# Output products placed between the third group's solve steps, and attention units whose probabilities are turned one unit later

## The chip, the cores and the metric

The kernel runs on one core of one Trainium2 chip. The metric is the device time of one execution, in microseconds (us). TensorE is called PE here, its weight loads PEld, VectorE DVE, ScalarE ACT, GpSimd POOL, and SP is the engine that issues the transfers (DMAs).

## What is computed

A decoder block with the layer norm behind each part, on x of 16 sequences x 64 tokens x 256, float32:

```
x = layernorm(x + A(x)); x = layernorm(x + B(x, ctx)); x = layernorm(x + F(x))
A: a gated delta rule with 12 heads (keys of 128, values of 32): q, k, v = short convolutions of x @ W,
   S = S*exp(g); delta = (v - k@S)*beta; S += k outer delta; o = q@S; norm and gate o; o @ Wo
B: self and cross attention, 16 query heads in 8 groups, heads of 128. q and k are layer-normed, inputs are
   rounded to fp8 by scales, the joined heads are rounded to fp8 and multiplied by wproj
F: 8 experts, the best 2 of them taken by a router, and a shared expert with a gate
```

## The kernel before

The kernel is three stages, each engine with a program of its own, written out by hand in the order in which it runs. Engines wait for each other through semaphores (`wait_ge`). An instruction that waits holds back all that stands behind it on its engine. The token matrix is 8 tiles of 128 tokens. Most matrices are held as a high and a low float16 part, so that one product is three matmuls (`split_mm`).

**The first stage** (`stage1`, up to 354.65 us) works in three groups of four heads. The recurrence is turned into triangular solves within each sequence. DVE inverts 32x32 blocks (`eliminate`, 62 instructions for a group, handed out in portions by `advance`). The inverse goes through DRAM to another layout (`inverse_out`, `inverse_in` on SP). PE then runs for each group the steps `solve(g, k, j)` for k = 0, 1, 2 and the token halves j = 0, 1, and `read_out(g, j)`. Each of them is 64 small matmuls. Between them ACT and DVE copy the result to where the next step reads it: `first`, `first_low`, `second`, `third`. Then ACT squares (`square_out`), DVE sums (`mean_square`), POOL takes the power -1/2 (`rms`), and DVE scales and gates (`gated`). PE turns the result (`on_turn`), and ACT and DVE cut it to a high and a low part (`on_high`, `on_low`), by half j of group g: index i = 2g + j. When all six are there, `output(i)` multiplies by Wo for two tiles each, i = 0 to 3, 18 matmuls a piece. `residual(i)` adds x and takes mean and variance on DVE. POOL makes the factors for four tiles at a time (`deviation`), and DVE normalises twice, once for the following attention's input (`twice_normalised`) and once for x (`normalise`). `turn_x`, `affine_x`, `by_input` and `quant_x` bring the first tile to fp8.

`keep_running(n)` issues n matmuls of 128x512 on PE whose result nobody reads.

Beside this, the engines prepare the 16 chunks of attention weights (`cut`): a load on SP, for most a mean on DVE (`cut.mean`) and a subtraction on POOL (`cut.center`) or both on ACT (`cut_average`, `cut_center`), the high part on ACT (`cut_high`) and the low part on DVE or POOL (`low_step`). These instructions stand between the steps of the solves on the same queues. All engines finish the first stage before the second begins.

**The second stage** (in `stage23`) has 32 attention units, four for each tile of 128 tokens: two of self attention (unit number mod 4 = 0, 1), two of cross attention (2, 3). The engines run `unit(l, n, m, te)`, in which three units overlap: unit n has its scores and softmax, the unit ahead m = n + 1 has its projections (`chunk(m, c)` for q, q, k and v), norms (`mean_square`, `inv_dev`, `scale`), transposes (`turn`) and `affine`, and the unit before l = n - 1 has its products with the values (`values`) and their rounding to fp8 (`quant_values`). In every unit with n mod 4 = 1 the tile before, te, is multiplied by wproj (`project`, 32 matmuls) and added to x (`tile_sums`, `tile_out`). Units 0 to 7 carry preparations, units 8 to 30 also cut the expert weights (`up_high` on ACT, `up_low` on POOL). The softmax of unit n runs: `scores` on PE, `spread` on DVE, exponential on ACT, `inv_sum` (a sum and a reciprocal) on DVE, the product on POOL (line 2262), the transposes `turn_p` on PE, the copy `copy_p` on ACT. The transposed probabilities and the product of `project` share one PSUM bank, `ptb`.

**The third stage** is the experts; the change does not reach beyond its first instructions.

## Time and profile before

| | us |
|---|---|
| median of 3 runs (858.68 to 863.58) | 863.07 |
| profiled execution | 861.65 |
| its span on the core | 859.9 |
| PE busy in the span | 731.1 (85%) |
| DVE busy | 656.9 (76%) |
| ACT busy | 508.7 (59%) |
| POOL busy | 411.8 (48%) |

The span runs from the first to the last instruction on the core, and the execution's time has 1.75 us around it. Times of instructions below are counted from the start of the span. A row of the timeline gives start, duration, engine, line and operation, the written and read tensors, the shape and the number of instructions; in brackets stands how long the engine sat idle before it, and what released it. A row of the windows gives, for a stretch of time, what each engine was busy, and then the granted PE clock as a share of full speed: 1.00 is 2.4 GHz and 0.50 is 1.2 GHz.

### The profile page before, as it was taken

To read this page: it belongs to the slowest core of one execution; us is meant where nothing else is said; L and a number is where in the kernel's file an instruction comes from. 1 tells how busy PE (TensorE), PEld (TensorE's weight loads), DVE (VectorE), ACT (ScalarE), POOL (GpSimd) and SP (SyncE) were. 2 spreads that over 40 slices of the span, in tenths; PEclk is the share of its full clock that TensorE was granted. 3 is DMA by queue.
4 is the path that set the end of the run, shared out by engine and by line. 5 is a ranking of instruction groups with operands and counts; after the bars stand their busy time and mean duration, and the time that the engine had idled before them with its cause. 6 is when DMAs were issued, how large, how long until landed. Compare 5 with 4: busy or idle time off the path is not lost.

```text
span 859.9 us, 19160 instructions
## 1 busy us (share of the span) xinstructions
PE 731.1 (85%) x6974; PEld 486.8 (57%) x6974; DVE 656.9 (76%) x1251; ACT 508.7 (59%) x1521; POOL 411.8 (48%) x452
## 2 busy tenths in 40 slices
PE   3699788788786996477889999999999879999996
PEld 1255355455564664244556665656565647777775
DVE  4979799587879948679998889898989884544343
ACT  4499666544459465577767768686877632422221
POOL 1844363354453365566746666676667681000000
PEclk9999899988898759699999999999999989999999
DMA  6021101510292500212500000000003000000000
GB/s 207 5 72 20 35 10 20 96 20 14 61 290 67 157 26 1 98 51 89 213 1 2 2 0 1 0 0 0 1 1 106 1 1 2 7 7 13 6 7 13
DMA packets 59271, 36.98 MB, mean 43 GB/s; under 512 B 41184, under 2 KB 50240, under 8 KB 59200
## 3 DMA queue, kind: packets, MB, share of 16 engines
q1 hardware_dynamic: 59200, 36.03, 15.2%
q8 instruction: 45, 0.74, 0.4%
q14 instruction: 26, 0.21, 0.1%
HBM read 30.99 MB, written 5.03 MB: 42 GB/s over the span
## 4 chain that ended last, share of the span: by engine, by line
PE 32%; DVE 12%; ACT 5%; POOL 4%; issue 4%; DVEq 0%; POOLq 0%; ACTq 0%
POOL rq L2244 3%; DVE qn L2344 3%; PE ptb L1955 3%; PE ptb L2042 3%; PE scb L2042 2%; PE scb L1925 2%; PE pjB L1900 2%; PE pv L1945 2%; PE pjC L1914 2%; PE vb L1900 2%; PE pjC L1900 2%; PE pjA L2017 2%; PE pjC L2017 2%; PE pjA L1900 2%; ACT sq L2100 2%
## 5 line engine op out<-in xcount | busy, mean ns | idle before, releaser
L2244 POOL TENSOR_TENSOR rq<-rq,mhalf 128x4 f32<-128x4 f32 x96 | 107.0, 1114 | 7.5
L1210 POOL TENSOR_TENSOR acc<-acc,far 128x488 f32<-128x488 f32 x54 | 58.0, 1076 | 101.2 <-DVE acc L1361 101.1
L1361 DVE SCALAR_TENSOR_TENSOR acc<-ring,cw,acc 128x504 f32<-128x504 f32 x108 | 79.1, 734 | 21.3 <-ACT far L999 19.9
L719 PE MATMUL ring<-region 128*128 128x512 f16 (+1 forms) x156 | 54.1, 362 | 25.4 <-DVE acc L1361 13.9
L998 ACT ACTIVATE acc<-ring,cw 128x512 f32<-128x512 f32 x54 | 36.9, 684 | 57.3 <-PE ring L721 56.5
L2305 POOL TENSOR_TENSOR gs_xq<-gs_xq,spare 128x1 f32<-128x1 f32 x8 | 1.5, 192 | 123.3 <-DVE gs_xq L2498 123.3
L2243 POOL TENSOR_TENSOR rq<-ms,epsw 128x4 f32<-128x4 f32 x96 | 22.7, 236 | 75.3 <-ACT sq L2100 74.6
L720 PE MATMUL ring<-region 128*128 128x512 f16 (+1 forms) x156 | 54.0, 360 | 0.0
L721 PE MATMUL ring<-region 128*128 128x512 f16 (+1 forms) x156 | 53.9, 360 | 0.0
L2114 ACT ACTIVATE qT<-pjA,prm 128x512 f32<-128x512 f32 x32 | 24.9, 778 | 42.3 <-PE pjA L1914 42.3
L2479 DVE SCALAR_TENSOR_TENSOR region<-pjC,gs_xq 128x176 f32<-128x176 f32 (+1 forms) x40 | 16.0, 433 | 38.9 <-ACT gs_xq L2196 38.5
L2196 ACT ACTIVATE gs_xq<-pjA 128x352 f32<-128x352 f32 x24 | 11.1, 464 | 57.1 <-PE pjC L2017 57.1
L2262 POOL TENSOR_TENSOR sc<-sc,rc 128x512 f32<-128x512 f32 x32 | 33.4, 1044 | 20.6 <-DVE rc L2365 20.6
L1900 PE MATMUL pjA<-region,gs_xq 128*128 128x512 f16 x128 | 35.3, 401 | 9.2 <-PEq L596 9.2
L1406 DVE TENSOR_TENSOR Yt<-gs_xq,Ue 128x31 f32<-128x31 f32 (+15 forms) x93 | 41.6, 447 | 1.9
L880 PE MATMUL small<-woh 128*128 128x512 f16 x118 | 38.6, 477 | 4.8 <-DVE qe L1430 4.8
L2100 ACT ACTIVATE sq<-pjB 128x128 f32<-128x128 f32 x128 | 33.8, 282 | 14.9 <-PE pjB L1900 14.9
L1410 DVE TENSOR_TENSOR gs_xq<-gs_xq,Yt 128x31 f32<-128x31 f32 (+15 forms) x93 | 39.8, 428 | 2.1
L719 PEld LDWEIGHTS ring<-region 128*128 128x128 f16 x156 | 17.2, 110 | 42.2 <-issue 26.6
L1925 PEld LDWEIGHTS scb<-kT,qT 128*64 128x64 f32 x1024 | 32.4, 138 | 15.1 <-ACT kT L2114 9.2
L2375 DVE TENSOR_TENSOR cat<-pv,rsm 128x512 bf16<-128x512 f32 x64 | 40.8, 680 | 0.0
L2479 DVE SCALAR_TENSOR_TENSOR region<-vb,gs_xq 128x176 f32<-128x176 f32 (+1 forms) x40 | 16.1, 432 | 31.7 <-ACT gs_xq L2196 31.6
(348 smaller groups left out, 2298.4 us busy)
## 6 DMA issues: line engine op xcount, KB each, us to landing
region<-in_w SPq DMA_DIRECT2D x8, 512.0 KB, 4.8
region<-in_wproj SPq DMA_DIRECT2D x8, 512.0 KB, 5.8
region<-in_wu SPq DMA_DIRECT2D x4, 704.0 KB, 6.6
gs_xq<-in_w SPq DMA_DIRECT2D x4, 640.0 KB, 5.7
kq<-in_w SPq DMA_DIRECT2D x4, 512.0 KB, 7.8
region<-in_wd SPq DMA_DIRECT2D x4, 512.0 KB, 5.6
ud_dram<-region SPq DMA_DIRECT2D x48, 32.0 KB, 1.7
Ue<-ud_dram SPq DMA_DIRECT2D x3, 512.0 KB, 3.3
```

What stands on the lines that cost most here:

```text
L719: pe.matmul(out, stat_h, mov_h, start=start, stop=False)
L720: pe.matmul(out, stat_h, mov_l, start=False, stop=False)
L721: return pe.matmul(out, stat_l, mov_h, start=False, stop=stop)
L1210: pool.tensor_tensor(a[:, :, 3:], a[:, :, 3:], f[:, :, 0:T - 3], ALU.add).then_inc(summed, 1)
L1361: i = v.scalar_tensor_tensor(dst, src, cw[:, c, 3 - tap:4 - tap], dst, ALU.mult, ALU.add)
L1406: last = ch.mark(v.tensor_tensor(y, Yn[:, 0:n, s:s + 1].broadcast_to([P, n, m]), Ue[:, s:s + 1, s + 1:].broadcast_to([P, n, m]), ALU.mult))
L1900: i = pe.matmul(chunk_bank(c)[:], x, w, start=j == 0, stop=j == len(terms) - 1)
L1925: i = pe.matmul(scb[h * T:(h + 1) * T, g * P + b * T:g * P + (b + 1) * T], qT[:, q, g, b, h, :], kT[:, q, g, s], start=True, stop=True)
L2042: i = pe.matmul(yb[t.parity][:, 0:D], a[:, q, c], w[:, b, :], start=b == 0 and x == 0, stop=b == NB3 - 1 and x == 2)
L2100: i = act.activation(sq[:, c, h], pj[c][:, h * P:(h + 1) * P], ACT.Square, scale=P ** -0.5, accum_out=ms[:, c, h:h + 1])
L2244: pool.tensor_tensor(rq[:, c], rq[:, c], mhalf[:], ALU.pow).then_inc(rq_done.sem, 1)
L2375: i = v.tensor_tensor(cat[:, 8 * u:8 * u + 8, b * T:(b + 1) * T], pv[b][:].rearrange("p (h s) -> p h s", s=T), over(rsm[:, 8 * u:8 * u + 8 ...
```

## The change

In the first stage, on PE, `output` becomes `output(i, tt, groups)`: one tile, and the products of groups 0 and 1 apart from those of group 2. The first ones are issued between the solve steps of the third group, the others after `on_turn(4)` and `on_turn(5)`. The fillers change with them. Two of the turned halves and the last output get PSUM banks of their own. The factors of the double normalisation are made for two tiles at a time, and the chunks' steps are placed anew on ACT, DVE and POOL.

In the second stage `turn_p` and `copy_p` of a unit move into the next one: on PE behind that unit's scores, on ACT behind its first `mean_square`. `project` goes behind `values`; on DVE the third `scale` goes ahead of `inv_sum`, and `tile_sums` behind `quant_values`. The turn that comes next after a product in `ptb` waits for `tile_sums`; it is now that of the unit with n mod 4 = 1, issued in the unit behind it. `quant_values` waits only for the first eight matmuls of `project` where it waited for all.

```diff
 PE, first stage
-        order += [("n2", 2)] + [("on", i) for i in range(6)] + \
-                 [("out", i) for i in range(4)]
+        order += [("n2", 2)] + [("on", i) for i in range(4)] + [("out", i) for i in range(3)]
+        apart = {("on", 4): gram[1], ("on", 5): sol[1], ("out", 3): small}
...
+                def output(i, tt, groups):
+                    if tt == 0 and 0 in groups:
+                        pe.wait_ge(onl_done, 3 + i // 2)
+                        pe.wait_ge(s_wol, 1)
+                        claim(pe, "out", i)
+                    if 2 in groups:
+                        pe.wait_ge(onl_done, 5 + i // 2)
+                    out = bank("out", i)
+                    tok = slice((2 * i + tt) * P, (2 * i + tt + 1) * P)
+                    for g in groups:
+                        mm = split_mm(out[:, tt * D:(tt + 1) * D], onTh[:, g, tok], onTl[:, g, tok], woh[:, g, :],
+                                      wol[:, g, :], tt == 0 and g == 0, tt == 1 and g == NG - 1)
+                    if tt == 1 and 2 in groups:
+                        mm.then_inc(out_ready, 1)
...
                 keep_running(8)
                 n2_turn(2)
-                keep_running(12)
+                keep_running(6)
                 solve(1, 0, 0)
...
-                for k in range(3):
-                    for j in range(2):
-                        solve(2, k, j)
-                        keep_running(2)
+                solve(2, 0, 0)
+                keep_running(3)
+                solve(2, 0, 1)
+                keep_running(3)
+                solve(2, 1, 0)
+                output(0, 0, (0, 1))
+                solve(2, 1, 1)
+                output(0, 1, (0, 1))
+                solve(2, 2, 0)
+                output(1, 0, (0, 1))
+                solve(2, 2, 1)
+                output(1, 1, (0, 1))
                 read_out(2, 0)
-                keep_running(2)
+                output(2, 0, (0, 1))
                 read_out(2, 1)
-                keep_running(24)
+                output(2, 1, (0, 1))
+                keep_running(14)
+                output(3, 0, (0, 1))
+                output(3, 1, (0, 1))
                 on_turn(4)
-                keep_running(6)
+                for i in range(2):
+                    for tt in range(2):
+                        output(i, tt, (2,))
                 on_turn(5)
-                output(0)
-                output(1)
-                output(2)
-                output(3)
+                for i in range(2, 4):
+                    for tt in range(2):
+                        output(i, tt, (2,))
 ACT, first stage
                 cut_high(7)
+                cut_high(8)
                 cut_average(9)
                 third(2, 0)
                 cut_center(9)
                 third(2, 1)
                 cut_high(9)
+                cut_high(10)
+                cut_high(11)
                 square_out(2, 0)
                 square_out(2, 1)
-                cut_high(8)
-                cut_high(10)
                 cut_average(13)
+                on_high(4)
                 cut_center(13)
+                on_high(5)
                 cut_high(13)
-                on_high(4)
-                on_high(5)
-                cut_high(11)
                 cut_high(12)
-                for t in range(4):
-                    affine_x(t)
+                affine_x(0)
+                affine_x(1)
                 cut_high(14)
+                affine_x(2)
+                affine_x(3)
+                cut_high(15)
                 for t in range(4, NT):
                     affine_x(t)
-                cut_high(15)
 POOL, first stage
                 cut.center(pool, 12)
+                twice_deviation(0)
+                twice_deviation(1)
+                cut.center(pool, 14)
+                by_input(0)
+                twice_deviation(2)
+                twice_deviation(3)
+                deviation(0)
+                deviation(1)
                 cut.low_step(pool, 13)
-                deviation(0)
-                cut.center(pool, 14)
-                deviation(1)
-                by_input(0)
 DVE, first stage
-                advance(inv, 22)
+                advance(inv, 20)
                 second(1, 0)
-                advance(inv, 7)
+                advance(inv, 9)
                 second(1, 1)
...
                 on_low(2)
                 on_low(3)
+                cut.mean(v, 8)
                 cut.low_step(v, 4)
                 first_low(2, 0)
                 cut.low_step(v, 5)
                 first_low(2, 1)
                 cut.low_step(v, 6)
                 second(2, 0)
+                cut.mean(v, 10)
                 second(2, 1)
                 cut.low_step(v, 7)
-                cut.mean(v, 8)
-                cut.mean(v, 10)
+                cut.low_step(v, 8)
+                cut.mean(v, 12)
+                cut.low_step(v, 10)
                 mean_square(2, 0)
                 mean_square(2, 1)
-                cut.low_step(v, 8)
-                cut.mean(v, 12)
+                cut.low_step(v, 11)
                 gated(2, 0)
-                cut.low_step(v, 10)
+                on_low(4)
                 gated(2, 1)
-                on_low(4)
+                residual(0)
                 on_low(5)
+                twice_normalised(0)
+                residual(1)
+                residual(2)
+                twice_normalised(1)
+                residual(3)
                 cut.mean(v, 14)
-                residual(0)
-                residual(1)
-                cut.low_step(v, 11)
-                twice_normalised(0)
-                residual(2)
-                residual(3)
                 cut.low_step(v, 12)
-                twice_normalised(1)
                 quant_x(0)
+                twice_normalised(2)
+                twice_normalised(3)
                 normalise(0)
                 normalise(1)
 PE, second stage
+                    if n.off % UN == 1:
+                        yt_done.wait(pe, Tile(n.off // UN - 1, n.reg, 1), 1)
...
                         i = pe.matmul(ptb[:, 0:D], cat[:, h, :], wp[:, h, :], start=h == 0, stop=h == NH2 - 1)
+                        if h == NH2 // UN - 1:
+                            i.then_inc(cat_used.sem, 1)
...
                     if n is not None:
                         scores(n)
+                    if l is not None:
+                        turn_p(l)
                     if m is not None:
                         chunk(m, 1)
                         chunk(m, 2)
                         chunk(m, 3)
+                    if l is not None:
+                        values(l)
                     if te is not None:
                         project(te, l)
-                    if l is not None:
-                        values(l)
                     if m is not None:
                         turn(m, 0)
                         turn(m, 1)
                         turn(m, 2)
-                    if n is not None:
-                        turn_p(n, te)
 ACT, second stage
                         mean_square(m, 0)
+                    if l is not None:
+                        copy_p(l)
+                    if m is not None:
                         mean_square(m, 1)
...
-                    if n is not None:
-                        copy_p(n)
...
-                down_high(0)
                 x_high(0)
                 x_high(1)
+                copy_p(LAST.before())
+                down_high(0)
 DVE, second stage
-                        wp_ready.wait(v, Tile(l.off // UN - 1, l.reg, 1), 1)
+                        cat_used.wait(v, Tile(l.off // UN - 1, l.reg, 1), 1)
...
                         scale(m, 0)
                         scale(m, 1)
+                        scale(m, 2)
                     if n is not None:
                         inv_sum(n)
-                    if m is not None:
-                        scale(m, 2)
-                    if te is not None:
-                        tile_sums(te)
                     if l is not None:
                         quant_values(l)
                     if te is not None:
+                        tile_sums(te)
                         tile_out(te)
```

## Rows read from the trace of the kernel before

**Rows 1.** Windows: start:end and length, PE, PEld, DVE, ACT, POOL busy, clock, DMA.
```profile
447.67:672.40 224.73, 213.53 (x2078) 141.06 (x2077) 198.71 (x355) 166.60 (x702) 149.96 (x195) 1.00 0.03 11
```
**Rows 2.** Waits in that stretch: total us, times, longest us.
```profile
PE pjC L1914 <- DVE qn L2344: 10.0, 12, 0.9
...
DVE y L2405 <- PE ptb L1955: 8.9, 6, 1.5
```
**Rows 3.** Windows: one tile's four units, from scores to scores.
```profile
486.57:495.51 8.94, 8.09 (x81) 5.12 (x80) 8.46 (x15) 7.07 (x32) 6.53 (x8) 1.00 0.01 2
495.51:504.63 9.12, 8.08 (x81) 5.11 (x80) 8.47 (x15) 6.92 (x32) 6.50 (x8) 1.00 0.00 0
504.63:516.72 12.09, 12.06 (x117) 8.68 (x116) 9.90 (x21) 7.24 (x32) 7.12 (x10) 1.00 0.00 0
516.72:525.57 8.85, 8.74 (x84) 5.52 (x84) 7.79 (x14) 7.87 (x32) 6.16 (x8) 1.00 0.00 0
```
**Rows 4.** Timeline of DVE in the same tile.
```profile
491.36 0.69 DVE L2344 TENSOR_TENSOR qn<-pjB,rq 128x512 f32<-128x512 f32 x1 [0.24 <-POOL rq L2244]
...
492.68 0.20 DVE L2365 RECIPROCAL rc<-sm 128x8 f32<-128x8 f32 x1
...
494.77 1.01 DVE L400 TENSOR_SCALAR cat<-cat 128x1024 bf16<-128x1024 bf16 x1
...
515.39 0.43 DVE L400 TENSOR_SCALAR cat<-cat 128x1024 bf16<-128x1024 bf16 x1
```
**Rows 5.** Timeline of POOL beside it.
```profile
493.97 1.53 POOL L2280 TENSOR_TENSOR region<-region  x1
```
**Rows 6.** Timeline of PE and of ACT, end of the tile's projecting unit.
```profile
515.90 0.77 ACT L2114 ACTIVATE kT<-pjC,prm 128x512 f32<-128x512 f32 x1
...
515.23 0.60 PE L1935 MATMUL ptb<-identity,sc 128*128 128x128 f32 x4
515.66 1.03 PE L1900 MATMUL pjA<-region,gs_xq 128*128 128x512 f16 x4
516.72 1.15 PE L1925 MATMUL scb<-kT,qT 128*64 128x64 f32 x32
```
**Rows 7.** SP's timeline and its transfers: KB each, us from issue to landing.
```profile
237.68 0.88 SPq L671 DMA_DIRECT2D xf_xn<-yd_dram  x1
...
xf_xn<-yd_dram SPq DMA_DIRECT2D x1, 128.0 KB, 4.0
```
**Rows 8.** Timeline of PE, solve steps of the second and third group.
```profile
237.93 4.43 PE L880 MATMUL small<-woh 128*128 128x512 f16 x12
242.29 2.06 PE L844 MATMUL gram<-V,xf_xn 64*64 64x32 f32 x64
...
291.65 2.16 PE L844 MATMUL gram<-w,uo_ln 64*64 64x32 f32 x64 [0.97 <-DVE w L1419]
...
299.23 3.63 PE L844 MATMUL gram<-w,xf_xn 64*64 64x32 f32 x64
```
**Rows 9.** Windows by the clock: before and within group 2, group 3, outputs.
```profile
238.85:242.25 3.40, 3.40 (x9) 0.96 (x7) 3.07 (x11) 0.11 (x1) 3.21 (x2) 0.50 1.08 210
242.30:265.30 23.00, 21.02 (x535) 17.55 (x534) 18.60 (x40) 16.93 (x52) 8.23 (x6) 1.00 0.81 243
293.50:316.30 22.80, 22.80 (x337) 18.30 (x333) 9.87 (x15) 8.78 (x23) 8.60 (x4) 0.50 0.26 76
328.00:336.00 8.00, 8.00 (x72) 6.94 (x72) 6.32 (x14) 1.86 (x3) 2.86 (x3) 1.00 0.01 2
```
**Rows 10.** Timeline of DVE at group 2's step, `cut.mean`, first residual, and the end.
```profile
250.86 1.39 DVE L1425 TENSOR_TENSOR w<-V,gram 64x512 f32<-64x512 f32 x2 [3.22 <-PE gram L844]
...
279.40 1.21 DVE L275 TENSOR_REDUCE wmean<-far 128x8 f32<-128x1024 f32 x1
...
330.24 0.69 DVE L1462 SCALAR_TENSOR_TENSOR w<-ring,X 128x512 f32<-128x512 f32 x1 [0.38 <-PE ring L721]
...
352.02 2.35 DVE L336 SCALAR_TENSOR_TENSOR region<-kq,region 128x1024 f16<-128x1024 f32 x2
```

More of the change, by code:

```diff
@@ L42 @@
 BY_ACT = (0, 1, 2, 9, 13)
-HIGHS = (0, 1, 2, 3, 4, 5, 6, 7, 9, 8, 10, 13, 11, 12, 14, 15)
+HIGHS = (0, 1, 2, 3, 4, 5, 6, 7, 8, 9, 10, 11, 13, 12, 14, 15)
 class Tile:
@@ L565, in stage1 @@
                 order.append(("n2", s // 42))
-        order += [("n2", 2)] + [("on", i) for i in range(6)] + \
-                 [("out", i) for i in range(4)]
+        order += [("n2", 2)] + [("on", i) for i in range(4)] + [("out", i) for i in range(3)]
         place = {item: m for m, item in enumerate(order)}
         released = {"conv": conv_done, "v": v_copied, "gate": gs_done, "n2": n2t_copied, "on": onl_done, "out": res_done}
+        apart = {("on", 4): gram[1], ("on", 5): sol[1], ("out", 3): small}
         def bank(kind, k):
-            return ring[place[kind, k] % 3]
+            return apart[kind, k] if (kind, k) in apart else ring[place[kind, k] % 3]
         def claim(pe, kind, k):
+            if (kind, k) in apart:
+                return apart[kind, k]
             m = place[kind, k]
@@ L864, in on_turn @@
                     mm.then_inc(onT_ready, 1)
-                def output(i):
-                    pe.wait_ge(onl_done, 5 + i // 2)
-                    pe.wait_ge(s_wol, 1)
-                    out = claim(pe, "out", i)
-                    for tt in range(2):
-                        tok = slice((2 * i + tt) * P, (2 * i + tt + 1) * P)
-                        for g in range(NG):
-                            mm = split_mm(out[:, tt * D:(tt + 1) * D], onTh[:, g, tok], onTl[:, g, tok], woh[:, g, :],
-                                          wol[:, g, :], g == 0, g == NG - 1)
-                    mm.then_inc(out_ready, 1)
+                def output(i, tt, groups):
[12 more added lines that the diff above has]
+                        mm.then_inc(out_ready, 1)
                 def keep_running(n):
@@ L905, in turn_x @@
                         pe.wait_ge(cut.prm_loaded, 32)
-                        pe.wait_ge(on_done, 2 * NG)
                     if t >= 4:
@@ L1476, in twice_normalised @@
                 def twice_normalised(i):
-                    v.wait_ge(rs_done, 2 * i + 1)
-                    for t in range(4 * i, 4 * i + 4):
+                    v.wait_ge(rx_done, i + 1)
+                    for t in range(2 * i, 2 * i + 2):
                         v.tensor_scalar(xn[:, t], row(t), mv[:, t, 0:1], rx[:, t:t + 1], ALU.subtract,
@@ L1748, in stage23 @@
         x_done = sem("x2_done")
+        cat_used = sig("cat_used", 1)
         wu = cut.region[:, 0:NC3 * ew.size].bitcast(F16).rearrange("p (c l k n) -> p c l k n", c=NC3, l=2, k=KT)
@@ L1927, in scores, with turn_p @@
                     i.then_inc(sc_ready.sem, 1)
-                def turn_p(n, te):
+                def turn_p(n):
                     p_done.wait(pe, n, 1)
                     pt_used.wait(pe, n.before(), 1)
-                    if te is not None:
-                        yt_done.wait(pe, te, 1)
+                    if n.off % UN == 1:
+                        yt_done.wait(pe, Tile(n.off // UN - 1, n.reg, 1), 1)
                     for g in range(4):
@@ L2048, in _ @@
                     x_turn(t)
+                turn_p(LAST.before())
                 values(LAST.before())
@@ L2060, in front @@
                         if first and (t.off, c) == (0, 0):
-                            turn_p(LAST, None)
+                            turn_p(LAST)
                         if first and (t.off, c) == (0, 3):
@@ L2387, in unit @@
                         scale(m, 1)
+                        scale(m, 2)
                     if n is not None:
                         inv_sum(n)
-                    if m is not None:
-                        scale(m, 2)
-                    if te is not None:
-                        tile_sums(te)
                     if l is not None:
```

15 lines of the change are left out of this document (8 added, 7 removed).

## The prediction

> **What bounds the kernel now.** I read the windows by stage first, then the waits, then single units, and the timelines of what the change touches.
>
> The attention stretch of units 7 to 29 lasts 224.7 us at full clock, 9.8 us a unit. PE is busy for 213.5 us of it and DVE for 198.7 [rows 1]. Two waits stand out there: PE waits 10.0 us, in 12 units, for the third scaled product of DVE, and DVE waits 8.9 us, in 6 units, for `project` [rows 2]. The new order goes at both. The windows of one tile show who bounds each of its four units, 39.00 us together [rows 3]. In the first two, of 8.94 and 9.12 us, DVE is busy for 8.5, and in the first of them its only wait is 0.24 us [rows 4]: DVE bounds them, and PE's wait is the slack of the other engine. In the third, the projecting one, PE is busy for 12.06 of 12.09 us. In the fourth PE is busy for 8.74 of 8.85.
>
> In the first stage the chain goes from the inverse on DVE through the transfers to PE's solve steps, from there through ACT, POOL and DVE to the first residual at 330.24, and ends with DVE's last instruction at 354.37 [rows 10]. PE ran the second group's steps at a clock of 1.00 and most of the third group's at 0.50 [rows 9].
>
> **Attention units.** I lay out a tile anew.
>
> *The two units that DVE bounds.* The reciprocal starts at 492.68 and the first rounding step (L400) 2.09 us later, 0.80 us into POOL's cut of the expert weights, which started 1.29 us after the reciprocal [rows 4, 5]. L400 takes 1.01 us there and 0.43 us where POOL does nothing beside it [rows 4]: it was held up for 0.58 us, to 2.67 us after the reciprocal. In the new order the third scaled product no longer stands between them, about 0.6 us of DVE's time, so L400 comes 1.48 us after the reciprocal, still behind the start of POOL's cut (1.29), and waits for the same end: 1.19 us. The 0.6 us that were moved ahead are given back as waiting. DVE's unit is 8.94 less its wait of 0.24 plus 0.6, that is 9.3 us.
>
> *The projecting unit.* PE bounds it. One would think that `turn_p` only changes place. But the scores of the next unit start at 516.72, just behind ACT's third affine, which ends at 516.67 [rows 6]. ACT's three affines follow PE's transposes, and `turn_p` (0.43 us, from 515.23 to 515.66) lies in their shadow. Moved behind the scores it leaves the shadow: the scores come no earlier, and 0.45 us are added behind them. 12.09 becomes 12.55 us. DVE's wait for `project` goes, but DVE does not bound this unit.
>
> *The unit behind it.* It gets the same 0.45 us. Its `turn_p` also waits for `tile_sums`, which now stands behind a whole `quant_values` on DVE. DVE starts a unit about 4.3 us behind PE once DVE bounds the units before it (start of its work, two reductions and the first product, then PE's turns, affines and scores), and needs 9.3 + 0.5 us to the sum: 14.1 us after the projecting unit's start. PE gets there at 12.55 + 1.1 for the scores = 13.65. The wait is some 0.4 us, and behind it on PE stand all chunks of the unit, and on ACT two of the three mean squares. 8.85 + 0.45 + 0.4, less a wait of PE that goes, is 9.45 us.
>
> A tile is 9.3 + 9.3 + 12.55 + 9.45 = 40.6 us against 39.0. Over the 22 units from 8 on (5.5 tiles) that is **+8.8 us**. Units 0 to 7 have no expert cut on POOL, and I leave them at no change. The bounds: without the longer hold-up and without the wait for the sum a tile is 8.7 + 8.7 + 12.55 + 9.05 = 39.0, no change; if PE's wait goes in full, -10.0 [rows 2]; if L400 is held up for a whole cut of 1.53 us [rows 5] in three units of each tile, some +14.
>
> **First stage, second group.** The filler in front of `solve(1,0,0)` goes from 12 to 6 matmuls. Twelve took from 237.93 to 242.29 [rows 8]. The last transfer of the inverse was issued at 237.68 and landed 4.0 us later, at 241.7 [rows 7], so the step can start only 0.6 us earlier. Six fillers end near 239.6 (four at full clock, then 0.43 us each, from eight in 3.4 us), and PE then stands idle for 2.1 us. The clock was 0.50 here, and came back only after the fillers had kept PE busy for 3.40 us of 3.40 [rows 9]. I take it that it now does not come back. What steps with a few fillers do at that level is seen in the third group: five periods in 22.8 us at 0.50, 4.55 us each, with 3.63 us for a step where the full clock takes 2.06 [rows 8, 9]. The third step then ends at 241.7 + 2 x 4.55 + 3.63 = 254.4. DVE waits for it in the middle of the inverse now until 250.86 [rows 10], hence +3.6 us. Two instructions of the inverse that were done before this wait are now behind it: +0.8. After the turns of the first group's halves, the densest work there, I let the clock return, with 0.3 us of further waiting: **+4.7 us** for the inverse, and everything behind it moves along. Bounds: -0.6 if the clock is back at once. If it stays low, four later steps and their fillers lose 2 us each, less what the inverse covers: about +9.8.
>
> A rule of the Trainium skill speaks for less. *TensorE: Matmul & The Clock Gate*, under "What's actually happening", has it that the idle state is the throttled one and that a busy PE releases the throttle. By that rule the clock would be back soon after the first slow step, and the sum 872.9 (below). The trace disagrees with its simple form: PE was busy for 22.80 us of 22.80 at 0.50 [rows 9].
>
> **First stage, third group.** The `cut.mean` placed before `first_low(2,0)` costs 1.4 us with its small second instruction [rows 10]. PE waited for that copy for 0.97 us [rows 8], has 0.5 us more filler, and so now waits 1.8 us. In the trace the clock fell after the wait of 0.97, so I take it as low again. A piece of `output` is six matmuls of 256 columns: 0.11 us each at full clock (72 in 8.0 us), 0.22 at half, 1.3 us in place of 0.9 for two fillers [rows 9]. With the later start and half a clock the last `read_out` ends at 319.9 where it ended at 316.4. Then come 1.3 us of output, 14 fillers in 4.6, 1.3 of output: `on_turn(4)` starts at 327.1. Turn, high part and low part take 0.6 each, `gated(2,1)` 1.4, and the first residual starts at 330.3, as now. It needs only half the turned products, and that just pays for what was placed ahead. Behind it DVE has 24.1 us now. The new order adds `on_low(5)` (0.6) and waits for the two-tile factors and for POOL's input of the first tile, which stands behind a `center` whose mean comes late: 25.6 us. **+1.5 us**. Bounds: if the clock holds, a step and its output take 2.7 us, the last `read_out` ends near 308.6, POOL's two powers in sequence then limit, and the first residual is at 318.5: -10.3. Above, +4.
>
> **Sum.** 861.65 for the profiled execution, of which 859.9 is its span, + 4.7 + 1.5 + 8.8 = **876.6 us**. The median of the runs, 863.07, is 1.4 us above that execution, less than the spread of the runs.
>
> **Rivals.**
> *The clock returns at once* in the second group. For it: dense work brought it back at 242.3. Against it: the 22.8 us. Its steps add 1.0, not 4.7: 872.9.
> *No hold-up on DVE.* L400 slips in ahead of POOL's cut (0.2 us decide), and the sum is in time. The stage stays at 39.0 a tile: 867.9. Against it: POOL had nothing between its two operations.
> *The clock holds in the third group*, -10.3 in place of +1.5: 864.8. For it: outputs are denser than fillers. Against it: the longer wait right before.
> *Faster.* Both waits of rows 2 were worth what they show: PE's 10.0 us go because `scale(2)` comes first, and the third group keeps the clock (-10.3). With 0 in the second group that is 841.4, with the slow second group 846.1, with the low clock in the third 857.9. It decides the sign if DVE can follow PE at 8.7 us a unit or less. Rows 3 speak against it.
> *The second group stays slow to its end*, +9.8: 881.7.
>
> **Numbers.** Chances: forecast 0.34, clock back at once 0.16, no hold-up 0.14, clock holds in the third group 0.11, faster 0.17, slow to the end 0.08. A change under 1%, 8.6 us, can't be told from none. Slower (above 871.7): forecast, slow to the end, half of the clock's return, 0.50. Faster (below 854.4): 0.17, its cases lying around that bound. Same: 0.33. The range is 857 to 883; it leaves out the faster cases. The forecast's own range, from the bounds of its terms, is 871 to 883.
>
> **What would show it.** A tile of 40.6 us in the windows; L400 near 1.6 us in the first two units; PE waiting for `y` at `turn_p`, 0.4 us a tile; scores that still start on ACT's kT. In the first stage a clock of 0.50 after 242, DVE's wait for the third step at 8 us or more, and again 0.50 from the third group's second step. A tile below 39 us, or a clock of 1.00 up to the last `read_out`, would make the prediction wrong.

## The result, and the profile after

The changed kernel takes **877.53 us** (median of four runs, 874.61 to 884.78) beside 863.33 for the kernel before (its three runs and a fourth of 866.08): a ratio of 1.018 (95% interval 1.013 to 1.023). It is slower by more than the noise; whether by more than 2% is not settled. The profiled execution is the fastest of the four, 874.61 us with a span of 872.8. Against the profiled execution before (861.65) that is +12.96 us: +5.1 in the first stage (its boundary on DVE moves from 354.7 to 359.8), -0.7 from there to the scores of unit 7, +6.4 in units 7 to 29, +2.1 behind them.

**Attention units.** The windows of the changed kernel: the stretch that answers to [rows 1], then the tile that answers to [rows 3], whose projecting unit is the third.

```profile
452.10:683.18 231.08, 215.52 (x2076) 141.46 (x2077) 213.88 (x353) 169.96 (x703) 151.54 (x194) 1.00 0.03 10
...
491.74:500.85 9.11, 8.14 (x81) 5.17 (x81) 8.87 (x15) 7.11 (x31) 6.50 (x9) 1.00 0.01 2
500.85:510.07 9.22, 8.14 (x80) 5.17 (x80) 8.80 (x15) 6.94 (x31) 6.48 (x9) 1.00 0.00 0
510.07:522.60 12.53, 12.23 (x117) 8.64 (x117) 12.15 (x19) 7.83 (x32) 8.20 (x10) 1.00 0.00 0
522.60:531.92 9.32, 8.91 (x84) 5.52 (x84) 7.34 (x16) 7.70 (x32) 5.39 (x10) 1.00 0.00 0
```

That is a tile of 40.18 us, where it was 39.0; counted from the unit ahead of them (9.46 us) it is 40.32. The tiles of the stretch take 40.0 to 40.3 us, those of the kernel before 38.8 to 39.0. PE's work per tile grew by less than 0.5 us; DVE's grew by 2.6 us. All of that is the first rounding step L400, whose mean went from 808 to 1506 ns (four a tile, 2.8 us):

```profile
L400 DVE TENSOR_SCALAR cat<-cat 128x1024 bf16<-128x1024 bf16 x24 | 36.1, 1506 | 0.8
```

DVE's timeline, changed kernel:

```profile
499.68 0.20 DVE L2401 RECIPROCAL rc<-sm 128x8 f32<-128x8 f32 x1
499.80 1.24 DVE L2411 TENSOR_TENSOR cat<-pv,rsm 128x512 bf16<-128x512 f32 x2
501.07 1.70 DVE L400 TENSOR_SCALAR cat<-cat 128x1024 bf16<-128x1024 bf16 x1
```

and POOL beside it:

```profile
499.96 1.04 POOL L2298 TENSOR_TENSOR sc<-sc,rc 128x512 f32<-128x512 f32 x1 [1.63 <-DVE rc L2401]
500.96 1.52 POOL L2316 TENSOR_TENSOR region<-region  x1
```

L400 starts 1.39 us after the reciprocal (2.09 before, [rows 4]) and ends 3.09 us after it (3.10 before). It is held from its start to 0.29 us past the end of POOL's cut: all of the 0.7 us that were moved away come back as waiting. POOL's 1.63 us of waiting ahead of the product matter below.

The projecting unit ends on ACT, as before: the next scores wait for the third affine (`kT`). PE's timeline has it, and then the waits of PE between 452 and 684 (total us, times, longest us):

```profile
522.60 1.15 PE L1956 MATMUL scb<-kT,qT 128*64 128x64 f32 x32 [0.30 <-ACT kT L2148]
...
PE pjA L1945 <- DVE qn L2380: 8.5, 10, 1.0
PE scb L1956 <- ACT kT L2148: 3.6, 14, 0.3
PE pjC L1945 <- DVE qn L2380: 1.2, 2, 0.6
PE ptb L1966 <- DVE y L2439: 1.0, 4, 0.3
```

PE's wait for DVE's products has not gone: 8.5 + 1.2 us, where it was 10.0 [rows 2]. DVE's wait for `project`, 8.9 us before, has.

**First stage.** DVE's timeline in the changed kernel; the first line answers to the step of the second group in [rows 10], the last is DVE's end:

```profile
249.12 1.38 DVE L1455 TENSOR_TENSOR w<-V,gram 64x512 f32<-64x512 f32 x2 [3.36 <-PE gram L848]
...
289.90 3.04 DVE L333 SCALAR_TENSOR_TENSOR region<-acc,prm,region 128x512 f16<-128x512 f32 x2
...
332.38 0.68 DVE L1492 SCALAR_TENSOR_TENSOR w<-ring,X 128x512 f32<-128x512 f32 x1
...
342.81 3.05 DVE L333 SCALAR_TENSOR_TENSOR region<-acc,prm,region 128x512 f16<-128x512 f32 x2
348.07 0.43 DVE L400 TENSOR_SCALAR gs_xq<-gs_xq 128x1024 bf16<-128x1024 bf16 x1 [2.22 <-POOL gs_xq L1275]
...
352.72 4.48 DVE L1514 TENSOR_SCALAR X<-w,mv,rs 128x256 f32<-128x256 f32 x8 [0.38 <-POOL rs L1269]
357.12 2.35 DVE L336 SCALAR_TENSOR_TENSOR region<-kq,region 128x1024 f16<-128x1024 f32 x2
```

POOL's operations in three of those places:

```profile
290.07 2.33 POOL L283 TENSOR_TENSOR region<-region,wmean 128x1024 f32<-128x1024 f32 x1 [3.16 <-DVE wmean L277]
...
342.98 2.33 POOL L283 TENSOR_TENSOR kq<-kq,wmean 128x1024 f32<-128x1024 f32 x1 [4.26 <-DVE wmean L277]
...
353.97 2.11 POOL L329 TENSOR_TENSOR region<-far,region 128x1024 f16<-128x1024 f32 x1
```

A low step takes 1.4 us where POOL is idle, and 3.04 and 3.05 here, where POOL's centering of 2.33 us starts 0.17 us after it. The normalisation took 2.7 us and takes 4.48 beside POOL's low step. Each is another 1.6 to 1.8 us of holding up; the first comes from the mean moved forward, which sets off POOL's centering at once. PE's timeline has the wait for DVE's copy behind that low step:

```profile
241.49 2.05 PE L848 MATMUL gram<-V,xf_xn 64*64 64x32 f32 x64 [1.02 <-DMA xf_xn<-yd_dram]
...
293.82 3.62 PE L848 MATMUL gram<-w,uo_ln 64*64 64x32 f32 x64 [3.74 <-DVE w L1449]
```

and the windows over the second and the third group have the clock:

```profile
241.50:263.80 22.30, 21.16 (x534) 17.53 (x534) 17.69 (x40) 16.92 (x52) 8.40 (x6) 1.00 0.85 258
293.82:322.20 28.38, 28.38 (x415) 24.72 (x416) 14.76 (x20) 12.20 (x33) 6.93 (x3) 0.50 0.26 76
```

In this execution the second group ran at 1.00 in spite of the six fillers and the wait of 1.02 us. The third ran at 0.50, 4.95 us for a step and its output, behind a wait of 3.74.

### The profile page after: what moved, and what is told of

Its sections match the earlier page's. It is cut to its first block, busy times and chain, and to the rows that moved or that the text cites. A ratio compares the mean times of both kernels' runs of the same rounds, so it can differ in the third digit from the quotient of the medians.

```text
span 872.8 us, 19098 instructions
## 1 busy us (share of the span) xinstructions
PE 727.9 (83%) x6944; PEld 486.5 (56%) x6944; DVE 678.7 (78%) x1251; ACT 511.9 (59%) x1521; POOL 419.5 (48%) x456
## 4 chain that ended last, share of the span: by engine, by line
DVE 27%; PE 16%; issue 7%; POOL 6%; ACT 3%; DVEq 0%; POOLq 0%; ACTq 0%
DVE cat L400 4%; POOL rq L2280 4%; DVE cat L2411 4%; DVE qn L2380 3%; PE ptb L2075 3%; PE scb L2075 2%; DVE cat L403 2%; DVE sm L2399 2%; DVE cmag L401 2%; PE pjA L2050 2%; PE vb L2050 2%; PE pjB L2050 2%; PE pjC L2050 2%; DVE mx L2392 1%; DVE cmag L402 1%
## 5 line engine op out<-in xcount | busy, mean ns | idle before, releaser
L2280 POOL TENSOR_TENSOR rq<-rq,mhalf 128x4 f32<-128x4 f32 x96 | 105.0, 1094 | 7.5
L1956 PEld LDWEIGHTS scb<-kT,qT 128*64 128x64 f32 x1024 | 32.7, 138 | 22.8 <-ACT kT L2148 20.1
L400 DVE TENSOR_SCALAR cat<-cat 128x1024 bf16<-128x1024 bf16 x32 | 42.3, 1321 | 1.1
L1956 PE MATMUL scb<-kT,qT 128*64 128x64 f32 x1024 | 37.1, 226 | 6.7 <-ACT kT L2148 5.0
L1976 PEld LDWEIGHTS pv<-PT,V 64*128 64x128 f32 x512 | 31.1, 187 | 16.3 <-issue 12.2
```

What stands on the lines that cost most here:

```text
L400: ch(v.tensor_scalar(yv, yv, F8MAX, -F8MAX, ALU.min, ALU.max))
L1956: i = pe.matmul(scb[h * T:(h + 1) * T, g * P + b * T:g * P + (b + 1) * T], qT[:, q, g, b, h, :], kT[:, q, g, s], start=True, stop=True)
L2280: pool.tensor_tensor(rq[:, c], rq[:, c], mhalf[:], ALU.pow).then_inc(rq_done.sem, 1)
```

## Experiments

Ratios are to the kernel before on the same chip. "The boundary" is where DVE starts on the second stage.

**1. The attention units alone.** The second stage's part of the diff on the kernel before.

> The kernel before with the change of the attention units alone. Theory (both halves cost on their own and add up): between the two traces the stretch behind the first stage grew by 7.9 us, so 861.7 + 7.9 = 869.5 us, a tile of four units at 40.3 us where it was 39.0, and a first stage that ends at 354.7 as before. Rival (the units cost nothing alone; they are slow because the first stage ends otherwise): 862 us and a tile of 39.0.

870.6 us, ratio 1.011 (1.008 to 1.015), 1 us above the forecast. The boundary was at 354.1, the stretch behind it 9.0 us longer than before, the tile 40.33 (counted as the 40.32 above). The units cost by themselves; the end of the first stage has no part in it.

**2. The first stage alone.**

> The kernel before with the change of the first stage alone. Theory: the boundary of the stages moves from 354.7 to 359.8 and nothing else, 861.7 + 5.1 = 866.8 us, with units of 39.0 us a tile. Rival (the two halves overlap, and part of the 5.1 us is lost again in the second stage): under 864 us or over 869 us.

871.65 us, ratio 1.012 (1.008 to 1.016), twice the 5.1 us of the first comparison. That is the time of the rival (over 869), but not its reason: the units were at 39.0 a tile and the boundary was at 364.4. The windows of this run over the second group's first three steps:

```profile
241.20:254.70 13.50, 13.50 (x198) 10.87 (x198) 4.63 (x14) 6.41 (x23) 6.26 (x5) 0.50 1.01 363
```

and DVE's timeline at the third:

```profile
253.92 1.38 DVE L1455 TENSOR_TENSOR w<-V,gram 64x512 f32<-64x512 f32 x2 [8.48 <-PE gram L848]
```

The same instructions that ran at 1.00 in the profiled execution of the changed kernel ran at 0.50 here, and DVE waited 8.48 us where it had waited 3.36. The third group began 4.5 us later for it. With that set aside the two halves add up in the traces: spans 8.3 us (run 1) and 9.5 - 4.5 = 5.0 us over the kernel before, 13.3 together, beside 12.9 for the whole change. The medians add up less well, 9.5 and 10.5 beside 14.2 us; no trace says why.

**3. POOL's cut one place earlier.**
```
 inv_dev(m, 2)
+up_low(n)
 if n is not None: rc_done.wait(pool, n, 1); ... product of the probabilities
-up_low(n)
```


> The changed kernel, with POOL's cut of the expert weights one place earlier, ahead of the product of the probabilities, where POOL waits 1.6 us for the reciprocal. Theory (POOL's cut holds up the first rounding step L400 on DVE): L400 goes from 1.70 to 0.43 us in the first two units of a tile, these units from 9.1 and 9.2 us to about 8.5 each, where PE (8.14 us busy) bounds them, the tile from 40.3 to about 39, and the time from 874.6 to about 868 us. Rival 1 (L400 is slow for what it reads, whatever POOL does): L400 stays at 1.3 us on the mean, 874.6 us. Rival 2 (the cut holds up whatever DVE does beside it): the third scaled product or the sum of the probabilities takes 1.2 us longer instead, 874.6 us.

The group of L400 from unit 7 on (count, busy us, mean ns) in this run:

```profile
L400 DVE TENSOR_SCALAR cat<-cat 128x1024 bf16<-128x1024 bf16 x24 | 10.3, 427 | 0.8
```

and in run 1, where the cut stands in its old place:

```profile
L400 DVE TENSOR_SCALAR cat<-cat 128x1024 bf16<-128x1024 bf16 x23 | 35.7, 1552 | 0.8
```

The units (windows) were

```profile
488.03:497.10 9.07, 8.87 (x84) 5.52 (x84) 6.08 (x13) 7.70 (x32) 6.86 (x10) 1.00 0.00 0
497.10:505.89 8.79, 8.10 (x80) 5.16 (x81) 7.64 (x15) 7.11 (x31) 6.83 (x9) 1.00 0.01 4
505.89:514.76 8.87, 8.19 (x80) 5.16 (x80) 7.72 (x15) 7.01 (x31) 6.34 (x9) 1.00 0.00 0
514.76:527.29 12.53, 12.23 (x116) 8.65 (x117) 11.48 (x22) 7.71 (x32) 7.09 (x9) 1.00 0.00 0
```

39.26 us a tile. Both rivals fall: L400 is short once POOL is quiet, and neither the third product (0.69 us) nor the sum (0.68), which run beside the cut now, got longer. These read PSUM or reduce; L400 goes from SBUF to SBUF. The Trainium skill, *SBUF — State Buffer*, under "Who interferes with whom", has DVE in a two-port mode and GpSimd (POOL) fully block one another for a whole instruction over a shared pair of ports, and a DVE instruction with two inputs in SBUF contend with a GpSimd one that reads SBUF; the measured 1.70 us beside a cut of 1.52 agree. The first two units still take 8.8 and not 8.5 us: DVE now waits 22.1 us in all for POOL's powers (between 450 and 670), and the tile is still above the 39.0 of the kernel before. The time, 875.73 us, does not show the gain of the tile: in this trace the second group ran at 0.50 from end to end and the boundary was at 365.6. Behind the boundary it took 508.0 us, 5.0 less than the changed kernel.

**4. The mean of piece 8 later.**
```
-cut.mean(v, 8)
 cut.low_step(v, 4); first_low(2, 0); ...; second(2, 0)
+cut.mean(v, 8)
 cut.mean(v, 10)
```


> The changed kernel, with the mean of cut piece 8 put back from ahead of the low step of piece 4 to behind the second solve step's product, where it stood before. Theory (the mean costs its own 1.4 us and, as it sets off POOL's centering at once, another 1.6 us in which DVE's low step is held up: 3.04 us in place of 1.41): PE's wait ahead of the third group's third step goes from 3.74 to about 0.7 us, the clock still falls there (in the kernel before it fell behind a wait of 0.97 us), the first residual comes 3 us earlier, and the time is 874.6 - 3 = 871.6 us. Rival 1 (the clock stays at 1.00 through the six steps with output products between them): 2.7 us a step and output in place of 4.95, the last read-out 12 us earlier, the first residual some 8 to 10 us earlier, about 865 us. Rival 2 (piece 8 itself becomes late for DVE's last low steps): no gain, 874.6 us.

The low step took 1.40 us and PE's wait was 0.70. The clock did not fall there; it fell at 304, behind a wait of 1.51 us for the second product, which now stood behind two means. Windows of the two parts:

```profile
292.17:304.00 11.83, 10.32 (x275) 9.31 (x276) 11.55 (x16) 3.80 (x14) 3.79 (x2) 1.00 0.47 137
306.15:315.90 9.75, 9.75 (x140) 8.61 (x141) 3.42 (x6) 9.01 (x18) 2.25 (x2) 0.50 0.06 24
```

The first residual came at 324.3 instead of 332.4, the 8 us of rival 1, although this execution too had the second group at 0.50 (DVE's wait 8.24 us). The traced execution took 868.1 us, though, and the median is 873.9: the other three were slower, and no trace of them says where.

**5. Twelve fillers again** ahead of the second group's first step, in the changed kernel.

> The changed kernel with twelve fillers again in place of six ahead of the second group's first step. In three of the four traces that hold the new first stage (with six fillers) the second group's steps ran at a clock of 0.50 and DVE waited 8.2 to 8.5 us for the third one; in the profiled run of the changed kernel the clock was back and it waited 3.4. Theory (six fillers leave the clock to chance, twelve bring it back): a clock of 1.00 from the first step on, DVE's wait 3.2 to 3.4 us, a median about 874 us where the changed kernel has 877.5, and less spread. Rival (what came earlier decides, not these fillers): DVE's wait again 8 us or more in the trace, a median of 877 us or more.

876.15 us, ratio 1.014 (1.011 to 1.018), not told apart from the changed kernel (1.013 to 1.023), and between theory (874) and rival (877). The first step ran at 1.00 (2.06 us), as expected; DVE's wait was 4.68 us, between the two. But the clock fell at 250.8, in the fourth step, behind a gap of 1.05 us within the third ("issue"). That execution was the slowest of its four. Over all fourteen traces of this study the count is this: with six fillers the first step took 3.6 us in three of five, with twelve 2.05 to 2.16 us in nine of nine. In two of the nine the clock fell later in the group.

**6. The end of the first stage in another order.**
```
 DVE:  gated(2, 0); +cut.mean(v, 14); on_low(4) ... residual(3); -cut.mean(v, 14); cut.low_step(v, 12)
 POOL: center(12); center(14); twice_deviation(0); low_step(13); twice_deviation(1); by_input(0);
       twice_deviation(2); twice_deviation(3); deviation(0); deviation(1)
```


> The changed kernel with the end of the first stage in another order: on DVE the mean of cut piece 14 behind the first gated product of the third group, where DVE waits; on POOL the centering of 14, the low step of 13 and the input of the first tile earlier, where POOL waits. Theory (POOL's large operations held up DVE by 1.6 us at the low step of 12 and 1.8 us at the second normalisation, and POOL's input came 2.2 us late): from the first residual to DVE's last low step 27.1 us become 20 to 21, and the median goes from 877.5 to about 871 us. Rival 1 (the low step of 13, now beside residuals and their statistics, holds these up instead): 23 to 24 us, about 874 us. Rival 2 (the boundary of the stages hangs on something else): no gain.

872.63 us, ratio 1.012 (1.010 to 1.015), where the changed kernel has 1.018; the intervals overlap, so the gain rests on the trace. From the first residual to DVE's last low step 21.9 us, between theory and rival. Low step 12 (1.38 us) and the second normalisation (2.67) were free, POOL's input in time; what was held up instead is a first normalised pair, beside POOL's low step of 13:

```profile
336.43 2.53 DVE L1508 TENSOR_SCALAR xf_xn<-w,mv,rx 128x256 f32<-128x256 f32 x2 [0.54 <-POOL rx L1263]
```

That pair took 0.73 us in the changed kernel. It goes from SBUF to SBUF; the residuals, which read PSUM, kept their 0.68 us.

**7. The mended first stage with the old units:** runs 4, 5 and 6 together, and `on_turn(4)` ahead of the pieces of `output(3)`.

> The kernel before with the new first stage alone, and in it all of what was found: twelve fillers in the second group, the mean of piece 8 later, the end in the order of the run before this, and the last turned half ahead of the last output piece. Attention units as in the kernel before. Theory: the boundary of the stages at 359.8 - 6 (end) - 3 (mean) - 1 (turn) = about 350 us, where the kernel before has 354.7: 857 us, ratio 0.995. Rival 1 (the clock now holds through the third group): boundary near 343 us, 850 us. Rival 2 (the new first stage is slow for a reason not yet named): 861 us or more.

**854.77 us, ratio 0.991 (0.988 to 0.994)**, between the theory's 857 and rival 1's 850. The boundary at 344.6, 10.2 us before the old one and near rival 1's 343, with the clock at 1.00 up to the sixth step; of that the span keeps 6.9 us, since the clock fell twice more at the end of the third stage, from 837.8 on. So the new first stage gains 0.9% as soon as DVE's order does not take it back. How much of that is the output products between the third group's steps, and how much the rest of the new order, no run separates.

**8. The mended first stage with the new units** and run 3's cut.

> The same mended first stage, with the new attention units and POOL's cut ahead of the product of the probabilities. From unit 7 on the run with that cut took 415.7 us to the end where the kernel before takes 412.2, and its first eight units 0.7 us less. Theory: 2.8 us above the run with the mended first stage alone, about 860 us. Rival (the attention units gain more from an earlier start or a better clock): level with that run or below it.

856.89 us (ten runs, 853.35 to 865.99), ratio 0.995 (0.991 to 0.998), 2.1 us above run 7, where 2.8 were expected. The two intervals overlap, so the rival (level) is not ruled out.

**9. The third product first, and nothing else.**
```
 scale(m, 0); scale(m, 1)
+scale(m, 2)
 inv_sum(n)
-scale(m, 2)
```


> The kernel before with one edit: DVE's third scaled product ahead of the sum of the probabilities, everything else of the units as it was (probabilities turned at the unit's end, sums ahead of the values' quantisation). Theory (the 0.6 us that are moved ahead of the reciprocal come back as hold-up of L400 by POOL's cut, and the later probabilities hold up PE's turn at the unit's end): L400 from 1.0 to 1.7 us in the first two units of a tile, these at 9.3 to 9.4 us each instead of 8.94 and 9.12, the projecting unit at 12.1 and the one behind it at 8.9 to 9.1, since the turn of the probabilities stays in ACT's shadow: a tile of 39.6 to 39.8, and 861.7 + 4 = 866 us, ratio 1.004. Rival (PE's wait of 10.0 us for that product goes and nothing comes in its place): 852 us. Second rival (the longer projecting unit of the changed kernel came from this order too): projecting unit 12.5, 869 us or more.

**894.66 us, ratio 1.040 (1.032 to 1.048):** far from the 866 and the 852 us, and not the second rival's case either, as the projecting unit stayed at 12.09. The L400 of 1.70 us came as expected, but the other units took 10.1 to 11.35 us. The window of the longest, and PE's timeline in it:

```profile
493.42:504.77 11.35, 9.45 (x82) 5.50 (x81) 10.25 (x17) 7.14 (x30) 6.97 (x8) 0.89 0.01 1
...
502.16 0.97 PE L1935 MATMUL ptb<-identity,sc 128*128 128x128 f32 x4 [1.29 <-POOL sc L2262]
```

POOL's:

```profile
501.06 1.04 POOL L2262 TENSOR_TENSOR sc<-sc,rc 128x512 f32<-128x512 f32 x1 [1.63 <-DVE rc L2365]
```

and DVE's:

```profile
499.46 0.69 DVE L2344 TENSOR_TENSOR qn<-pjC,rq 128x512 f32<-128x512 f32 x1 [0.56 <-POOL rq L2244]
```

The product waits for POOL's third power, the sum and the reciprocal for the product, POOL's product of the probabilities for the reciprocal, PE's turn for that, and behind the turn on PE stand the chunk and the scores with which the next unit begins. The whole chain lies within one unit, and it closes. The expectation had the later probabilities at about 0.1 us a unit; the waits list has 21.1 us in 16 waits of PE for them between 452 and 684. Part of the loss is the clock's: behind the wait of 1.29 us it had fallen (0.53 on the mean from 502.2 to 504.7, 0.89 on that of this unit, where the kernel before has 1.00), the turn took 0.97 us where the next unit has 0.66, and the chunk behind it 1.91 where it takes 1.03. In the changed kernel the turn stands in the next unit, outside this chain. That this is what makes the early product bearable is likely and not shown: the ratio is 1.040 without it and 1.011 with the whole of the new units (run 1), and no run has the early product and the later turn alone.

**10. The third group closer.** Run 7 with two swaps on DVE:
```
-cut.mean(v, 10)
 second(2, 1)
+cut.mean(v, 10)
 ...
-twice_normalised(0)
 residual(1)
+twice_normalised(0)
```


> The run with the mended first stage (854.8 us), with two moves on DVE: the mean of piece 10 from ahead of the second product of the third group's second step to behind it, and the second residual ahead of the first normalised pair. Theory: PE's wait of 1.4 us ahead of the sixth step goes, the clock, which fell to 0.50 behind that wait and behind the like wait of the run with the later mean, holds through that step; POOL's low step of 13 now runs beside a residual, which it does not hold up, and the first pair loses 1 us in place of 1.8: from the first residual to DVE's last low step 20.8 instead of 22.3 us, in all 854.8 - 1.5 to 4 = 851 to 853 us. Rival (the clock falls behind any wait there and the moves only shift waits): 854 to 856 us.

853.44 us, ratio 0.988 (0.984 to 0.993), between the theory's 853 and the rival's 854; its interval overlaps that of run 7. The clock was at 1.00 through the sixth step and fell after PE had waited 2.93 us for ACT's copy. The windows from the third step to the sixth's output:

```profile
293.55:304.50 10.95, 10.95 (x280) 9.79 (x280) 10.67 (x15) 3.02 (x10) 3.55 (x2) 1.00 0.50 148
```

From the first residual to the last low step 19.9 us (22.0 in run 7), the pair beside POOL's low step at 1.58 us.

**11. ACT's third product operands together.** Run 10 with
```
 third(2, 0)
+third(2, 1)
 cut_center(9)
-third(2, 1)
```


> The run before this one, with ACT's copy of the second half's last step (the third product's operands) ahead of its centering of piece 9 (3.2 us) instead of behind it. Theory: where the clock is at 1.00, the last read-out no longer waits for ACT, 1 to 3 us earlier; where it is at 0.50 the copy was in time, and the centering only gets later. 849 to 853 us. Rival (piece 9's high part, for which DVE waits 6.2 us, is late by those 1.2 us and more and decides): level with the run before or 1 to 3 us above it.

**848.78 us (six runs, 848.25 to 855.98), ratio 0.985 (0.981 to 0.988), the lowest of the study**, though not told apart from runs 10 and 12. Its traced execution is the slowest of the six and can't show why: PE waited 1.62 us ahead of the third step, the clock was 0.50 through the group, and the copies were in time either way. That the four runs near 848.5 are those in which the clock held is likely from their mean granted clock (0.942 to 0.944, where the traced one has 0.928), and not shown.

**12. The values in ACT's shadow.** Run 11's first stage with run 3's units, and in the projecting unit `values(l)` behind the three turns, `tile_sums` ahead of `quant_values`.

> The first stage of the run before this one, the new attention units with POOL's cut ahead of the product of the probabilities (tile 39.26 us, the projecting unit 12.53), and one more move: in the projecting unit the values' product comes behind the three turns instead of ahead of the projection, and DVE's tile sums ahead of its values. In both traces the next scores start 1.49 and 1.50 us after the third turn ends its share of PE's time, on ACT's third affine; in the kernel before, PE fills these 1.5 us with the turned probabilities and a chunk, in the changed one with the chunk alone. Theory (what stands in that shadow is free up to its length): the values' 1.09 us leave the unit and 1.09 + 0.95 in the shadow overrun it by 0.54, so 12.53 - 1.09 + 0.54 = 12.0 us; PE's wait for the sum goes, the unit behind it 8.9; a tile of 38.5 to 38.7, below the 39.0 of the kernel before, and 847 to 849 us in all. Rival (DVE, whose quantisation starts later in that unit, is late in the next): projecting unit 12.0 but 9.5 us or more behind it, tile 39.2, 851 us or more.

The windows of the tile:

```profile
465.80:474.88 9.08, 8.88 (x86) 5.53 (x85) 8.48 (x16) 7.40 (x31) 6.20 (x8) 1.00 0.01 2
...
492.55:504.54 11.99, 11.99 (x117) 8.73 (x117) 9.10 (x19) 8.18 (x32) 7.84 (x11) 1.00 0.00 0
```

The projecting unit 11.99 where 12.0 was expected, the unit behind it 9.08 (8.9 expected), the tile 38.74, 0.26 below the kernel before. 850.61 us, ratio 0.987 (0.982 to 0.991): above the 847 to 849 expected, and level with run 11. What stood in that shadow was free up to its length, which fits the price of taking the turn out of it.

## Why the prediction was right or wrong

The total, 876.6, lies between the traced 874.61 and the median 877.53. It is better than its terms.

**The attention units: +8.8 predicted, +6.4 in the stretch that this was worked out for, +7.8 with what lies around it.** The mechanisms were the right ones. Units of 9.3, 9.3, 12.55 and 9.45 were 9.11, 9.22, 12.53 and 9.32, so a tile cost 1.2 us and not 1.6. L400, forecast near 1.6 us, took 1.70: it started 0.1 us earlier and waited for the same end. Run 3 showed the hold-up, run 12 the shadow. PE's wait for the sum was 1.0 us in four waits of the stretch, some 0.2 us a tile and not 0.4. Two stretches that I set at nothing were not: the units ahead of unit 7 gained 0.7, the last two and the hand-over lost 2.1. What caused that is open.

**The second group: +4.7 predicted, about -1 in the profiled execution.** The step that failed is "I take it that it now does not come back": there it came back, which is the rival "The clock returns at once", and near its bound of -0.6 (the rival itself was priced at +1.0). Another step was off as well: PE was to stand idle for 2.1 us ahead of the first step, and waited 0.79 to 1.34 us in the five traces with six fillers. The wait does not tell the outcomes apart: 1.02 us where the clock came back (twice), 0.79, 0.99 and 1.34 where it did not. Where it did not, the working held nearly to the figure: steps 4.53 us apart (4.55 predicted), DVE's wait 8.24 to 8.48 us ("8 or more"), and in run 2 its step at 253.92 (254.4 predicted) and the third group 3.5 us later than before, for +4.7. In run 3 PE was at 0.50 for 31.34 us of 31.34 from the first step on (237.66 to 269.00), and still in the last read-out: the rival "stays slow to its end", +9.8, with the third group 52.5 us behind the first step, where the kernel before has 43.3. So the term takes one of several values, where the prediction has a single one; what decides between them, these runs do not show. The Trainium skill, *TensorE: Matmul & The Clock Gate*, under "What's actually happening", has activity release the throttle; these 31.34 busy us disagree with its simple form, as the 22.8 did [rows 9].

**The third group: +1.5 predicted, +6.1 measured.** This term was mis-sized, and in two steps. "The `cut.mean` costs 1.4 us" left out what it sets off: POOL's centering held the low step behind it for another 1.6, and PE waited 3.74 us, not 1.8. From there the clock was low and the steps 4.95 us apart, as worked out, but the first residual came at 332.38 instead of 330.3, in a group that had begun 1.0 us earlier: 3.1 us late. And the 25.6 us behind it were 27.1: I counted the late input and the added low part, and none of the two hold-ups of 1.7 and 1.8 us, although POOL's centering of 14 and low step of 13 were put beside DVE's work. Runs 4 and 6 showed both. I had read that hold-up in the units, between two rows, and did not look for it in the first stage.

**The errors cancel, and that is luck:** the second group 5.7 too high, the third 4.6 too low, the units 2.4 too high, and 1.4 of what was set at nothing.

The rival "clock holds in the third group" did not occur for the change as it is, with its 3.74 us of waiting ahead of the third step. In the new order the clock held through that step after waits of 0.60 to 1.05 us (runs 4, 7, 10, 12) and was at 0.50 in it after 1.21 to 6.16 (the changed kernel and runs 2, 3, 5, 6, 8, 11; in run 8 from within the step). In the old order, with fillers between the steps, it fell in the step or right behind it after 0.97, 1.05 and 1.42 (the kernel before, runs 9 and 1). So a short wait goes with it, and whether the output products in place of the fillers matter is not shown. In run 7 it held up to the sixth step and the first residual came at 322.2, where the rival had 318.5.

"Both waits were worth what they show" is refuted by the changed kernel itself: DVE's wait of 8.9 us went and the tiles grew; PE's 10.0 us stayed, as 9.7. Run 9 adds that with the product moved alone PE still waits 6.6 us for it and 21.1 us for the probabilities, whose reciprocal comes later for the move. The 10.0 us of [rows 2] were slack.

## What to carry to other kernels

Moving a small operation forward also moves what it releases on another engine: look what that engine starts, and which SBUF-to-SBUF work of DVE then stands beside it. Place POOL's large operations beside DVE's PSUM reads, reductions and waits; run 3 did it by one line (L400 from 1506 to 427 ns), runs 6 and 10 by reordering (27.1 us to 19.9). A wait of the engine that is not the bottleneck may be the slack of a chain that closes once a unit: follow the chain round before taking the wait away. And where a clock or a filler decides, a single trace shows one outcome of several.

## What the hardware showed that was not expected

- The same instructions, at the same place, ran at a clock of 1.00 in one execution and of 0.50 in another: PE's second group with six fillers, three slow of five; with twelve, nine of nine at 1.00 in the first step.
- PE kept busy by solve steps and two fillers between them did not get the full clock back in 31.34 us (run 3), nor with output products between them in 28.38 (changed kernel). Where the clock was at 1.00 when the steps began and PE did not wait between them, it stayed there for 10.95 us of 10.95 (run 10).
- DVE's work from SBUF to SBUF was held up to the end of POOL's large operation: 0.43 becomes 1.70 us, 1.41 becomes 3.05, 0.73 becomes 2.53. POOL's powers of 128x4 in the same stretches cost DVE's L401 to L404 nothing (0.43 and 0.69 us in both kernels).
